# Layer 0's normalization moves into ScalarE's copies of the window sums; one slice's hats are issued earlier; the last product is two operations

## Chip, cores and metric

The kernel runs on all 8 cores of one Trainium2 chip. Each core computes a quarter of the rows of one of the two images of the result. The metric is device time in microseconds (us) of the slowest core; less is better. The kernel before takes 191.85 us (median of three runs, 191.56 to 192.07).

## What is computed

Two residual layers stand one behind the other. Layer 0 samples a normalized image at four learned, fractional places per pixel, mixes the four samples with softmax weights, and multiplies by a 32 x 32 matrix. Its batch norm needs all pixels of both images, so each core computes all of layer 0. Layer 1 is a deformable 3 x 3 convolution on the core's own quarter.

```python
x = x + L0(gn(x))     # B, C, H, W = 2, 32, 64, 64
x = x + L1(gn(x))

def L0(bev):
    offsets = conv2d(bev, offset_w, offset_b)      # 4 places per pixel
    attn = softmax(conv2d(bev, weight_w, weight_b), axis=1)
    sampled = grid_sample_border(bev, base + offsets)
    aggregated = einsum('bkhwd,bkhw->bdhw', sampled, attn)
    y = conv2d(aggregated, proj_w)                 # 1 x 1
    return gelu(batchnorm(y))
```

The norm `gn` has one group per channel: per image and channel it is a scale and a shift. The weights of one pixel's samples add up to 1, so a normalized sample mix is the raw mix times the scale, plus the shift.

## The kernel before

**Layer 0 by windows.** Instead of gathering, the kernel holds a 5 x 5 window of raw pixels around each pixel, and gives each of the 25 taps a weight that is a product of two triangular "hats" and the softmax weight, added over the four places. The pixels go in 32 *pairs* of 128-pixel tiles (`r` = 0 to 31 in the code). Per pair:

- VectorE multiplies windows and weights (`weigh_windows`, L1539, `wprod`, 128 x 1600 elements, in three buffers). For five pairs (6, 12, 15, 20, 23) ScalarE makes the second tile instead, in 25 small operations (`weigh_tile`, L686, `act_prod`) given in pieces of 13 and 12 ahead of time, and VectorE has 128 x 800.
- TensorE transposes and adds the 25 taps in groups of four (`sum_windows`, L989, 14 operations a pair, into `ps_x`). This leaves four partial sums of 32 channels on the 128 partitions.
- After each odd pair ScalarE copies the sums of two pairs to SBUF (`copy_sums0`, L662, `ysumT`, numbered `c` = 0 to 15), and a pair later TensorE multiplies them by the projection (`fold_y`, L1016). Its 128-row matrix also adds the four partial sums. In the last pair the copy is made in halves (L669, L671).

**The norm** of image `b` comes in here in two places: VectorE scales the projection (`scale_fold`, L1570), and a product over 32 rows, the projection with the broadcast shift, opens each of the four banks of the result (`start_y`, L1004; banks 0 to 3, at pairs 3, 11, 9 and 15). All of `fold_y` is added onto it.

**The weights** come in five slices `m` = 0 to 4, from a convolution (`convolve0`, L946; `turn_slice`, L958). For each, VectorE runs twelve small operations (`next_window_weights`, L1476 to L1525) that a table spreads over the pairs. ScalarE's part (`exps0`) stands between: one Exp (L647, which waits for VectorE's logits, L1485), then five Abs (L651) and one Relu (L655), the hats. VectorE's operation 5 (L1498) waits for the Exp, and operation 8 (L1510) for the hats. Slice 4 feeds the pairs from 24 on.

**Order.** Each engine has its instructions in one queue, in the order of the program, and waits at semaphores; nothing is reordered. VectorE, TensorE and ScalarE each have their own loop over the pairs, and what stands at a given pair is said by tables. ScalarE's loop asks the table of VectorE's small operations where `exps0` stands:

```python
OPS_AT.update({CONV_FROM[m] + 6 + k: {m: ops} for m in (3, 4)      # CONV_FROM = {3: 7, 4: 14}
               for k, ops in enumerate((range(0, 5), range(5, 8), range(8, 12)))})
```

so slice 3's is at the head of pair 13 and slice 4's at the head of pair 20. The DMA queues of SyncE and GpSimd have no part in this: layer 0's loads are issued at the start.

**The end of layer 0.** After pair 31 VectorE takes the batch norm's statistics (`y_statistics`, L1565), and layer 1 follows: a table of corners is written to DRAM, and GpSimd gathers from it in 24 indirect transfers (L547) up to near the end.

Of the kernel before, what the change touches and what calls it, by code (L numbers as in the profile page):

```python
# [4 lines left out]
ALU = mybir.AluOpType  # L5
# [8 lines left out]
P = 128  # L14
# [6 lines left out]
GPIX = TT * P  # L21
# [66 lines left out]
               for k, ops in enumerate((range(0, 5), range(5, 8), range(8, 12)))})  # L88
FIRST_ROWS, SECOND_ROWS = (0, 2), (1, 3)
START_Y_AT = {9: 2, 15: 3}  # L90
# [31 lines left out]
def build(nc, x, conv_x, win_x, table_own, table_other, early, middle, later, columns, out):  # L122
    with ExitStack() as ctx:
# [129 lines left out]
        fold_of = [sb(f"fold{b}", [P, C]) for b in range(B)]  # L253
# [68 lines left out]
        win_used = sem("win_used")  # L322
        win_summed = sem("win_summed")
# [9 lines left out]
        fold_scaled = sem("fold_scaled")  # L333
# [269 lines left out]
        def _(act):  # L603
# [52 lines left out]

            def copy_sums0(c):

                act.wait_ge(win_summed, 2 * (c + 1))
                if c >= SUMS:  # L660
                    act.wait_ge(y_mm, Q * (c + 1 - SUMS))
                nc.scalar.activation(ysumT[:, c % SUMS, :], sum_bank[c % 2], ACT.Copy).then_inc(ysumT_copied, 1)  # L662

            def copy_last_sums0():

                c, half = NPAIR // 2 - 1, GPIX // 2
                act.wait_ge(y_mm, Q * (c + 1 - SUMS))
                act.wait_ge(win_summed, 2 * c + 1)
                nc.scalar.activation(ysumT[:, c % SUMS, 0:half], sum_bank[c % 2][:, 0:half], ACT.Copy).then_inc(ysumT_half, 1)  # L669
                act.wait_ge(win_summed, 2 * c + 2)  # L670
                nc.scalar.activation(ysumT[:, c % SUMS, half:GPIX], sum_bank[1 - c % 2][:, half:GPIX],  # L671
                                     ACT.Copy).then_inc(ysumT_copied, 1)
# [43 lines left out]
            def fallback():  # L716

                for n in range(len(AGAIN)):
# [4 lines left out]
                    nc.scalar.activation(ysumT[:, 0, :], sum_bank[0], ACT.Copy).then_inc(again["ysumT_copied"], 1)  # L723
# [97 lines left out]
        def _(pe):  # L821
# [150 lines left out]
            def sum_windows(r):  # L972
# [21 lines left out]
            def start_y(n):  # L994

                pe.wait_ge(fold_scaled, n // 2 + 1)
                pe.wait_ge(affine, AFFINE[0, n // 2])
                if n == 0:
                    pe.wait_ge(middle_in, 16)
                elif n == 1:  # L1000
                    pe.wait_ge(conv_read, 1)
                if n == 2:
                    pe.wait_ge(weights_in[1], 2)
                nc.tensor.matmul(y_bank[n], fold[0:C, :], aff[0:C, n // 2, 1:2].broadcast_to([C, GPIX]), start=True, stop=False)  # L1004

            def fold_y(c, quarters=range(Q)):

                n, i = c // CHUNKS0, c % CHUNKS0
                if c in (0, CHUNKS0):
                    start_y(n)  # L1010
# [23 lines left out]
            for r in range(NPAIR):  # L1034
# [14 lines left out]
                if r in START_Y_AT:  # L1049
                    start_y(START_Y_AT[r])  # L1050
# [9 lines left out]
            def fallback():  # L1060

                for n, (b, g) in enumerate(AGAIN):
# [14 lines left out]
                    if q == 0:  # L1077
                        start_y(j)
                    nc.tensor.matmul(y_bank[j][C * q:C * (q + 1), :], fold_of[b][:], ysumT[:, 0, :], start=False,
# [180 lines left out]
        def _(dve):  # L1260
# [267 lines left out]
            def weigh_windows(r):  # L1528
# [9 lines left out]
                w = ((i - first) * TT + 2 * jp) * WIN  # L1538
                nc.vector.tensor_tensor(  # L1539
# [57 lines left out]
            scale_fold(0)  # L1597
# [4 lines left out]
            for r in range(NPAIR):  # L1602
# [15 lines left out]
                if r == SCALE_AT + 2:  # L1618
                    end_weights(1)
                    scale_fold(1)  # L1620
# [307 lines left out]
```

## Time and profile before

| what | us |
|---|---|
| median of three runs (lowest, highest) | 191.85 (191.56, 192.07) |
| the profiled execution | 193.1 |
| its span, on the slowest core, core 7 | 191.3 |
| spans of the other seven cores | 182.1 to 186.5 |
| core 7: first product of the windows | 20.65 |
| core 7: statistics of the last bank of layer 0 | 112.74 to 113.44 |

The profile is of one execution, and its rows below are of core 7 where nothing else is said. The time of an execution is that of the slowest core, here 1.8 us over its span. Times inside are us from the first instruction. In a row, "idle before" is how long the engine had nothing to do ahead of the first of these instructions, and behind the arrow is what ended it; a row may stand for several instructions (x14), and its duration is then from the start of the first to the end of the last.

### The profile page before, as it was taken

The numbers are of one execution on the slowest core, as the hardware profiler recorded it, in microseconds if no ns is written. First come the engines' busy times: TensorE is split into PE (matmuls) and PEld (weight loads), VectorE is DVE, ScalarE is ACT, GpSimd is POOL, SyncE is SP. The second block draws the span as 40 slices with busy tenths as digits, with TensorE's granted clock in tenths as the row PEclk, the third lists the DMA queues.
The fourth block names the chain that finished last, engine by engine and source line by source line (L and its number), as shares of the span: only waits on it lengthen the run. The fifth ranks groups of instructions, "written<-read, shape, count | busy, mean of one in ns | idle before, by whom it ended". The sixth has DMA issues, their size and how long they took to land.

```text
span 191.3 us, 3291 instructions; the slowest of 8 cores (182.1 to 191.3 us)
## 1 busy us (share of the span) xinstructions
PE 151.2 (79%) x1281; PEld 97.2 (51%) x1281; DVE 138.3 (72%) x242; ACT 71.8 (38%) x219; POOL 31.2 (16%) x34
## 2 busy tenths in 40 slices
PE   7038775965999999985599965999799976987482
PEld 2022364654657945864588952575153433443361
DVE  0242999999966899939969826758598899975710
ACT  3004255660637975698012146255333311100110
POOL 2010000040000000000000001100565544453600
PEclk9999996999999999997569999699999999999958
DMA  5899999993000000000000000034111111011100
GB/s 114 223 322 298 320 340 311 308 324 149 0 0 3 0 0 3 4 2 0 0 3 0 0 3 2 0 109 125 41 31 40 28 27 44 15 27 45 34 26 24
DMA packets 6620, 16.00 MB, mean 84 GB/s; under 512 B 821, under 2 KB 3382, under 8 KB 6471
## 3 DMA queue, kind: packets, MB, share of 16 engines
q1 hardware_dynamic: 5543, 13.81, 23.0%
q0 software_dynamic: 768, 1.57, 3.3%
q10 hardware_dynamic: 288, 0.35, 0.9%
q8 instruction: 12, 0.20, 0.4%
q14 instruction: 9, 0.07, 0.1%
HBM read 14.49 MB, written 1.23 MB: 82 GB/s over the span
## 4 chain that ended last, share of the span: by engine, by line
PE 32%; DVE 20%; DMA 13%; issue 12%; POOL 11%; ACT 7%; SPq 2%; POOLq 0%; DVEq 0%; ACTq 0%
PE ps_x L989 17%; DVE wprod L1539 8%; POOL got L547 5%; DMA win<-table,idx 5%; POOL win L547 5%; ACT act_prod L686 4%; DMA raw_ahead<-in_x 4%; PE ps_pair L946 3%; DMA got<-table,idx 3%; DVE vprod L1514 3%; PE ps_raw L1155 1%; DVE vprod L1519 1%; SPq L492 1%; DMA table<-xc 1%; DVE stats L1574 1%
## 5 line engine op out<-in xcount | busy, mean ns | idle before, releaser
L989 PE MATMUL ps_x<-early,wprod 128*128 128x128 f32 x413 | 55.2, 290 | 12.6 <-DVE wprod L1539 12.5
L989 PEld LDWEIGHTS ps_x<-early,wprod 128*128 128x128 f32 x413 | 47.6, 142 | 21.8 <-DVE wprod L1539 10.6
L1539 DVE TENSOR_TENSOR wprod<-win,wwgt 128x1600 f32<-128x1600 f32 (+1 forms) x32 | 53.0, 1688 | 3.4 <-PE ps_x L989 3.3
L686 ACT ACTIVATE act_prod<-win,wwgt 128x32 f32<-128x32 f32 x125 | 27.5, 308 | 1.6 <-DVE wwgt L1525 1.6
L541 POOL TENSOR_TENSOR aff<-mv,power 128x1 f32<-128x1 f32 x4 | 3.7, 934 | 116.7 <-DVE mv L1290 116.7
L662 ACT ACTIVATE ysumT<-ps_x 128x512 f32<-128x512 f32 x15 | 8.9, 594 | 29.6 <-PE ps_x L989 29.6
L547 POOL DMA_INDIRECT got<-table,idx x12 | 12.7, 1061 | 19.3 <-DMA table<-xc 11.3
L547 POOL DMA_INDIRECT win<-table,idx x12 | 13.4, 1113 | 14.0 <-DMA win<-table,idx 9.4
L946 PE MATMUL ps_pair<-xc,wscaled 128*32 128x512 f32 (+1 forms) x96 | 12.3, 607 | 0.6 <-DMA xc<-in_conv_x 0.6
L1111 PE MATMUL ps_pair<-win 64*64 64x352 f32 x96 | 9.8, 479 | 2.8 <-DVE vprod L1427 1.4
L1111 PE MATMUL ps_later<-win 64*64 64x352 f32 x96 | 9.8, 479 | 0.8 <-issue 0.6
L747 ACT ACTIVATE xc<-ps_x 128x384 f32<-128x384 f32 x4 | 2.0, 492 | 21.0 <-PE ps_x L1138 21.0
L1124 PE MATMUL ps_x<-early,vprod 128*128 128x128 f32 x48 | 7.6, 298 | 2.3 <-DVE vlast L1440 1.9
L1574 DVE BATCH_NORM_STATS2 stats<-raw_ahead 128x6 f32<-128x512 f32 x6 | 3.9, 685 | 7.1 <-DMA raw_ahead<-in_x 7.1
L1124 PEld LDWEIGHTS ps_x<-early,vprod 128*128 128x128 f32 x48 | 5.7, 150 | 6.2 <-DVE vlast L1440 3.5
L1138 PE MATMUL ps_x<-early,prod 128*96 128x128 f32 x32 | 5.6, 301 | 3.8 <-DVE prod L1556 3.8
L1427 DVE TENSOR_TENSOR vprod<-ps_pair,rhat 128x704 f32<-128x704 f32 x8 | 7.1, 883 | 1.7 <-PE ps_pair L1111 1.7
L1138 PEld LDWEIGHTS ps_x<-early,prod 128*96 128x96 f32 x32 | 3.4, 134 | 8.1 <-DVE prod L1556 6.5
L1427 DVE TENSOR_TENSOR vprod<-ps_later,rhat 128x704 f32<-128x704 f32 x8 | 7.1, 886 | 0.4 <-PE ps_later L1111 0.4
L1556 DVE TENSOR_TENSOR prod<-win,wgt 128x384 f32<-128x384 f32 x4 | 2.2, 556 | 6.6 <-DMA win<-table,idx 6.6
L1514 DVE TENSOR_TENSOR vprod<-vprod 128x1600 f32<-128x1600 f32 (+1 forms) x4 | 6.9, 1721 | 0.1
L747 ACT ACTIVATE win<-ps_x 128x384 f32<-128x384 f32 x4 | 2.0, 491 | 13.0 <-PE ps_x L1138 13.0
(183 smaller groups left out, 206.0 us busy)
## 6 DMA issues: line engine op xcount, KB each, us to landing
win<-in_win_x SPq DMA_DIRECT2D x6, 640.0 KB, 17.7
xc<-in_conv_x SPq DMA_DIRECT2D x1, 2112.0 KB, 19.4
win<-in_win_x SPq DMA_DIRECT2D x6, 320.0 KB, 19.3
xc<-in_conv_x SPq DMA_DIRECT2D x1, 1280.0 KB, 11.8
later<-in_later SPq DMA_DIRECT2D x2, 622.0 KB, 24.0
xc<-in_conv_x SPq DMA_DIRECT2D x1, 768.0 KB, 15.2
raw_ahead<-in_x SPq DMA_DIRECT2D x1, 516.0 KB, 15.9
table<-xc SPq DMA_DIRECT2D x1, 468.0 KB
```

The lines of the kernel that those rows point to most:

```text
L547: pool.indirect_dma_start(into[t][:, s * P:(s + 1) * P], None, tab, bass.IndirectOffsetOnAxis(ap=idx[:, slot, k:k + 1], axis=0),).then_inc ...
L662: nc.scalar.activation(ysumT[:, c % SUMS, :], sum_bank[c % 2], ACT.Copy).then_inc(ysumT_copied, 1)
L686: ins = nc.scalar.activation(act_prod[k % 2][:, s * C:(s + 1) * C], win[:, n // 2, at + s * C:at + (s + 1) * C], ACT.Copy, scale=wwgt[:, m ...
L946: last = nc.tensor.matmul(conv_bank[m][32 * j:32 * (j + 1), i0 * P:i1 * P], wscaled[0:P, b, dy, :], rows, start=(dy == 0), stop=(dy == 2))
L989: last = nc.tensor.matmul(bank[0:m, t * P:(t + 1) * P], product[:, at + a:at + a + m], idn[:], start=(q == 0), stop=(q == len(cuts) - 1), ...
L1111: nc.tensor.matmul(ps_dense[n % 2][W * r:W * (r + 1), h * GPIX:h * GPIX + WROWS * C], chat[g % 2][W * h:W * (h + 1), pair, t * P + W * r:t ...
L1124: nc.tensor.matmul(bank[:, P:2 * P], vprod[:, t % 2, r, :], idn[:], start=(r == 0), stop=(r == HALF - 1), is_transpose=True)
L1138: last = nc.tensor.matmul(bank[0:GT * C, 0:P], prod[:, t % 2, q * GT * C:(q + 1) * GT * C], idn[:], start=(q == 0), stop=(q == CORNERS - 1 ...
L1427: nc.vector.tensor_tensor(dst, ps_dense[n % 2][:].rearrange("p (d n) -> p d n", d=2)[:, :, 0:WROWS * C].rearrange("p d (w c) -> p d w c", ...
L1514: made["hats"] = mark(nc.vector.tensor_tensor(square, side[:, N:2 * N, :].unsqueeze(3).broadcast_to([P, N, SIDE, SIDE]), side[:, 0:N, :].u ...
L1539: nc.vector.tensor_tensor(wprod[r % WPRODS][:, 0:tiles * WIN * C].rearrange("p (k n c) -> p k n c", k=tiles, c=C), taps, wwgt[:, m % 2, w: ...
L1574: return nc.vector.bn_stats(stats[:, h, :], raw[:, b, h * GPIX:(h + 1) * GPIX])
```

## The change

Part by part:

- **Norm.** `start_y` is gone, with its waits. ScalarE's copies of the sums change from Copy to Identity with a scale per partition (the norm's scale) and a bias per partition (a quarter of the shift, as four partial sums are added later). VectorE makes that quarter (`share_shift`, 128 x 1) where it scaled the projection (128 x 32). `fold_y` uses the projection as it was loaded and no longer adds onto a bank. The first copy of each image waits for `shift_shared`.
- **Hats.** ScalarE's `exps0` has a table of its own, a pair sooner for slices 2, 3 and 4: pairs 2, 12 and 19.
- **Last product.** Pair 31's product of 128 x 1600 is two of 128 x 800, and TensorE waits for them one by one.

```diff
+EXPS_AT = {0: 1, 2: 2, CONV_FROM[3] + 5: 3, CONV_FROM[4] + 5: 4}
-START_Y_AT = {9: 2, 15: 3}
...
+            def shifted(b):
+
+                return dict(bias=part_shift[:, b:b + 1], scale=aff[:, b, 0:1])
+
             def copy_sums0(c):
...
-                nc.scalar.activation(ysumT[:, c % SUMS, :], sum_bank[c % 2], ACT.Copy).then_inc(ysumT_copied, 1)
+                if c % (2 * CHUNKS0) == 0:
+                    act.wait_ge(shift_shared, c // (2 * CHUNKS0) + 1)
+                nc.scalar.activation(ysumT[:, c % SUMS, :], sum_bank[c % 2], ACT.Identity,
+                                     **shifted(c // (2 * CHUNKS0))).then_inc(ysumT_copied, 1)
...
             for r in range(NPAIR):
-                for m, ops in OPS_AT.get(r, {}).items():
-                    if 2 in ops:
-                        exps0(m)
+                if r in EXPS_AT:
+                    exps0(EXPS_AT[r])
...
-                pe.wait_ge(win_used, r + 1)
+                if r < NPAIR - 1:
+                    pe.wait_ge(win_used, r + 1)
                 for k in range(PAIR):
+                    if r == NPAIR - 1:
+                        pe.wait_ge(tile_weighed if k == 0 else win_used, 1 if k == 0 else r + 1)
...
-            def start_y(n):
-
-                pe.wait_ge(fold_scaled, n // 2 + 1)
-                pe.wait_ge(affine, AFFINE[0, n // 2])
...
-                nc.tensor.matmul(y_bank[n], fold[0:C, :], aff[0:C, n // 2, 1:2].broadcast_to([C, GPIX]), start=True, stop=False)
...
-                    nc.tensor.matmul(y_bank[n][C * q:C * (q + 1), i * P:(i + 1) * P], fold_of[n // 2][:], rows,
-                                     start=False, stop=(i == CHUNKS0 - 1)).then_inc(y_mm, 1)
+                    nc.tensor.matmul(y_bank[n][C * q:C * (q + 1), i * P:(i + 1) * P], fold[:, 0:C], rows,
+                                     start=True, stop=True).then_inc(y_mm, 1)
...
+                if r == NPAIR - 1:
+                    for k in range(PAIR):
+                        one = nc.vector.tensor_tensor(
+                            wprod[r % WPRODS][:, k * WIN * C:(k + 1) * WIN * C].rearrange("p (n c) -> p n c", c=C),
...
+                        one.then_inc(tile_weighed if k == 0 else win_used, 1)
+                    return
...
-            def scale_fold(b):
+            def share_shift(b):
 
                 dve.wait_ge(affine, AFFINE[0, b])
-                nc.vector.tensor_scalar(fold_of[b][:], fold[:, 0:C], aff[:, b, 0:1], None, ALU.mult).then_inc(fold_scaled, 1)
+                nc.vector.tensor_scalar(part_shift[:, b:b + 1], aff[:, b, 1:2], 1.0 / CORNERS, None,
+                                        ALU.mult).then_inc(shift_shared, 1)
```

**ScalarE around slice 4's hats**, pairs 17 to 21: copy 8, the second piece of pair 20 (`act_prod`, 1 + 11 operations), copy 9, the first piece of pair 23 (1 + 12), the Exp and the hats of slice 4 (`wshift`, then `vprod`), copy 10, the second piece of pair 23. Before:

```order
L662 ACTIVATE ysumT<-ps_x 128x512 [waits y_mm,win_summed]
L686 ACTIVATE act_prod<-win,wwgt 128x32 [waits win_summed,window_weights,win_in4]
L686 ACTIVATE act_prod<-win,wwgt 128x32 x11
L662 ACTIVATE ysumT<-ps_x 128x512 [waits y_mm,win_summed]
L686 ACTIVATE act_prod<-win,wwgt 128x32 [waits win_summed,window_weights,win_in4]
L686 ACTIVATE act_prod<-win,wwgt 128x32 x12
L647 ACTIVATE wshift<-wshift 128x64 [waits logit]
L651 ACTIVATE vprod<-vprod,early 128x128 [waits conv_read]
L651 ACTIVATE vprod<-vprod,early 128x128 x4
L655 ACTIVATE vprod<-vprod 128x640 [waits hat_abs]
L662 ACTIVATE ysumT<-ps_x 128x512 [waits y_mm,win_summed]
```

And now:

```order
L669 ACTIVATE ysumT<-ps_x,part_shift,aff 128x512 [waits shift_shared,y_mm,win_summed]
L695 ACTIVATE act_prod<-win,wwgt 128x32 [waits win_summed,window_weights,win_in4]
L695 ACTIVATE act_prod<-win,wwgt 128x32 x11
L648 ACTIVATE wshift<-wshift 128x64 [waits logit]
L652 ACTIVATE vprod<-vprod,early 128x128 [waits conv_read]
L652 ACTIVATE vprod<-vprod,early 128x128 x4
L656 ACTIVATE vprod<-vprod 128x640 [waits hat_abs]
L669 ACTIVATE ysumT<-ps_x,part_shift,aff 128x512 [waits y_mm,win_summed]
L695 ACTIVATE act_prod<-win,wwgt 128x32 [waits win_summed,window_weights,win_in4]
L695 ACTIVATE act_prod<-win,wwgt 128x32 x12
L669 ACTIVATE ysumT<-ps_x,part_shift,aff 128x512 [waits y_mm,win_summed]
```

The Exp and the six hat operations of slice 4 now stand ahead of copy 9 and the 13 pieces of pair 23. For slices 2 and 3 nothing stands between the old place and the new one, so ScalarE's order around them is as it was.

**TensorE at pair 9**, the end of slice 3's convolution (L946), `start_y` of bank 2 (L1004), `fold_y` of copy 3 (L1016) and the first of pair 10. Before:

```order
L946 MATMUL ps_pair<-xc,wscaled 32x512 x4
L1004 MATMUL ps_pair<-aff,middle 128x512 [waits weights_in1,affine,fold_scaled]
L1016 MATMUL ps_later<-ysumT,fold 32x128 [waits ysumT_copied]
L1016 MATMUL ps_later<-ysumT,fold 32x128 x3
L989 MATMUL ps_x<-early,wprod 128x128 [waits win_used,ysumT_copied]
```

And now:

```order
L955 MATMUL ps_pair<-xc,wscaled 32x512 x4
L1025 MATMUL ps_later<-ysumT,middle 32x128 [waits ysumT_copied]
L1025 MATMUL ps_later<-ysumT,middle 32x128 x3
L1001 MATMUL ps_x<-early,wprod 128x128 [waits win_used,ysumT_copied]
L1001 MATMUL ps_x<-early,wprod 32x128
```

One product of 512 columns is gone from between the convolution and the fold; the same happens at pairs 3, 11 and 15.

## Rows read from the trace of the kernel before

**Rows 1.** The page, chain that ended last: shares of the span by line.

```profile
PE ps_x L989 17%; DVE wprod L1539 8%; POOL got L547 5%; DMA win<-table,idx 5%; POOL win L547 5%; ACT act_prod L686 4%; DMA raw_ahead<-in_x 4%; PE ps_pair L946 3%; DMA got<-table,idx 3%; DVE vprod L1514 3%; PE ps_raw L1155 1%; DVE vprod L1519 1%; SPq L492 1%; DMA table<-xc 1%; DVE stats L1574 1%
```

**Rows 2.** Timeline, VectorE: start, us, instructions, [idle before <- releaser].

```profile
58.72 1.83 DVE L1539 TENSOR_TENSOR wprod<-win,wwgt 128x1600 f32<-128x1600 f32 x1 [3.09 <-PE ps_x L989]
...
70.61 7.93 DVE L1539 TENSOR_TENSOR wprod<-win,wwgt 128x1600 f32<-128x1600 f32 x5
...
78.80 0.21 DVE L1485 TENSOR_TENSOR wshift<-ps_later,wsoft 128x64 f32<-128x64 f32 x1
...
79.85 1.83 DVE L1539 TENSOR_TENSOR wprod<-win,wwgt 128x1600 f32<-128x1600 f32 x1 [0.19 <-PE ps_x L989]
84.84 0.22 DVE L1498 TENSOR_REDUCE wsoft<-wshift 128x16 f32<-128x64 f32 x1 [3.16 <-ACT wshift L647]
...
86.13 1.81 DVE L1539 TENSOR_TENSOR wprod<-win,wwgt 128x1600 f32<-128x1600 f32 x1
87.85 0.48 DVE L1510 TENSOR_TENSOR vprod<-vprod 128x320 f32<-128x320 f32 x1
...
91.84 0.98 DVE L1539 TENSOR_TENSOR wprod<-win,wwgt 128x800 f32<-128x800 f32 x1
...
104.08 5.28 DVE L1539 TENSOR_TENSOR wprod<-win,wwgt 128x1600 f32<-128x1600 f32 x3
```

**Rows 3.** Timeline, ScalarE.

```profile
60.62 0.60 ACT L662 ACTIVATE ysumT<-ps_x 128x512 f32<-128x512 f32 x1 [1.41 <-PE ps_x L989]
...
63.87 0.24 ACT L647 ACTIVATE wshift<-wshift 128x64 f32<-128x64 f32 x1
...
77.80 2.64 ACT L686 ACTIVATE act_prod<-win,wwgt 128x32 f32<-128x32 f32 x12
81.31 0.60 ACT L662 ACTIVATE ysumT<-ps_x 128x512 f32<-128x512 f32 x1 [0.86 <-PE ps_x L989]
...
84.56 0.24 ACT L647 ACTIVATE wshift<-wshift 128x64 f32<-128x64 f32 x1
...
87.54 2.64 ACT L686 ACTIVATE act_prod<-win,wwgt 128x32 f32<-128x32 f32 x12
```

**Rows 4.** Timeline, TensorE.

```profile
30.99 3.20 PE L989 MATMUL ps_x<-early,wprod 128*128 128x128 f32 x14 [3.57 <-DVE wprod L1539]
...
55.46 1.12 PE L1004 MATMUL ps_pair<-aff,middle 32*128 32x512 f32 x2
56.51 0.42 PE L1016 MATMUL ps_later<-ysumT,fold 128*32 128x128 f32 x8
...
72.85 1.75 PE L989 MATMUL ps_x<-early,wprod 128*128 128x128 f32 x14
...
88.08 2.72 PE L989 MATMUL ps_x<-early,wprod 128*128 128x128 f32 x14 [2.89 <-DVE wprod L1539]
92.88 1.75 PE L989 MATMUL ps_x<-early,wprod 128*128 128x128 f32 x7 [2.09 <-DVE wprod L1539]
...
108.51 3.28 PE L989 MATMUL ps_x<-early,wprod 128*128 128x128 f32 x28
```

**Rows 5.** Stretches A:B: length, each engine's busy time, granted clock, DMA.

```profile
31.00:34.00 3.00, 3.00 (x14) 2.72 (x14) 2.93 (x5) 1.04 (x5) 0.00 (x0) 0.50 0.93 312
...
96.00:99.30 3.30, 3.30 (x24) 2.70 (x24) 2.10 (x2) 0.60 (x1) 0.00 (x0) 0.57 0.02 5
99.30:102.00 2.70, 2.70 (x31) 2.30 (x29) 2.36 (x4) 0.60 (x1) 0.00 (x0) 1.00 0.00 0
```

**Rows 6.** Stretch 88 to 100 on core 2, then on core 7.

```profile
88.00:100.00 12.00, 10.32 (x90) 8.91 (x89) 11.80 (x12) 2.67 (x9) 0.00 (x0) 0.90 0.01 1
...
88.00:100.00 12.00, 9.83 (x57) 8.38 (x58) 10.26 (x12) 2.78 (x12) 0.00 (x0) 0.57 0.00 1
```

**Rows 7.** ScalarE's groups by line and form: count, busy us, mean ns.

```profile
L662 ACT ACTIVATE ysumT<-ps_x 128x512 f32<-128x512 f32 x15 | 8.9, 594 | 29.6 <-PE ps_x L989 29.6
...
L626 ACT ACTIVATE conv_out<-ps_raw,later 123x512 f32<-123x512 f32 x2 | 1.4, 687 | 3.6 <-PE ps_raw L909 3.6
...
L731 ACT ACTIVATE yq<-ps_later,aff 128x512 f32<-128x512 f32 x1 | 0.8, 778 | 2.7 <-DVE aff L1303 2.7
```

More of the change, by code:

```diff
@@ L252, in build @@
         fin_anew = ysumT[0:C, 0, :]
-        fold_of = [sb(f"fold{b}", [P, C]) for b in range(B)]
+        part_shift = sb("part_shift", [P, B])
         warm = sb("warm", [P, 1])
@@ L322, in build @@
         win_used = sem("win_used")
+        tile_weighed = sem("tile_weighed")
         win_summed = sem("win_summed")
@@ L332, in build @@
         y_stats = sem("y_stats")
-        fold_scaled = sem("fold_scaled")
+        shift_shared = sem("shift_shared")
         gelu = sem("gelu")
@@ L668, in copy_last_sums0 @@
                 act.wait_ge(win_summed, 2 * c + 1)
-                nc.scalar.activation(ysumT[:, c % SUMS, 0:half], sum_bank[c % 2][:, 0:half], ACT.Copy).then_inc(ysumT_half, 1)
+                nc.scalar.activation(ysumT[:, c % SUMS, 0:half], sum_bank[c % 2][:, 0:half], ACT.Identity,
+                                     **shifted(B - 1)).then_inc(ysumT_half, 1)
                 act.wait_ge(win_summed, 2 * c + 2)
                 nc.scalar.activation(ysumT[:, c % SUMS, half:GPIX], sum_bank[1 - c % 2][:, half:GPIX],
-                                     ACT.Copy).then_inc(ysumT_copied, 1)
+                                     ACT.Identity, **shifted(B - 1)).then_inc(ysumT_copied, 1)
             def weigh_tile(r, first, last):
@@ L716, in fallback @@
             def fallback():
-                for n in range(len(AGAIN)):
+                for n, (b, _) in enumerate(AGAIN):
                     act.wait_ge(again["conv_raw"], n + 1)
@@ L722, in fallback @@
                     act.wait_ge(again["turned"], TT * (n + 1))
-                    nc.scalar.activation(ysumT[:, 0, :], sum_bank[0], ACT.Copy).then_inc(again["ysumT_copied"], 1)
+                    nc.scalar.activation(ysumT[:, 0, :], sum_bank[0], ACT.Identity,
+                                         **shifted(b)).then_inc(again["ysumT_copied"], 1)
             def layer1():
@@ L992, in sum_windows, with y_bank_free @@
                 last.then_inc(win_summed, 1)
-            def start_y(n):
-                pe.wait_ge(fold_scaled, n // 2 + 1)
-                pe.wait_ge(affine, AFFINE[0, n // 2])
+            def y_bank_free(n):
                 if n == 0:
@@ L1001, in start_y @@
                     pe.wait_ge(conv_read, 1)
-                if n == 2:
+                elif n == 2:
                     pe.wait_ge(weights_in[1], 2)
-                nc.tensor.matmul(y_bank[n], fold[0:C, :], aff[0:C, n // 2, 1:2].broadcast_to([C, GPIX]), start=True, stop=False)
             def fold_y(c, quarters=range(Q)):
                 n, i = c // CHUNKS0, c % CHUNKS0
-                if c in (0, CHUNKS0):
-                    start_y(n)
+                if i == 0:
+                    y_bank_free(n)
                 pe.wait_ge(ysumT_half if quarters == FIRST_ROWS else ysumT_copied, 1 if quarters == FIRST_ROWS else c + 1)
@@ L1048, in _ @@
                     turn_shifts(1)
-                if r in START_Y_AT:
-                    start_y(START_Y_AT[r])
                 if r >= 3 and r % 2:
@@ L1076, in fallback @@
                     j, q = 2 * b + g % 2, g // 2
-                    if q == 0:
-                        start_y(j)
-                    nc.tensor.matmul(y_bank[j][C * q:C * (q + 1), :], fold_of[b][:], ysumT[:, 0, :], start=False,
+                    nc.tensor.matmul(y_bank[j][C * q:C * (q + 1), :], fold[:, 0:C], ysumT[:, 0, :], start=True,
                                      stop=True).then_inc(again["y_mm"], 1)
@@ L1538, in weigh_windows @@
                 w = ((i - first) * TT + 2 * jp) * WIN
+                if r == NPAIR - 1:
+                    for k in range(PAIR):
+                        one = nc.vector.tensor_tensor(
+                            wprod[r % WPRODS][:, k * WIN * C:(k + 1) * WIN * C].rearrange("p (n c) -> p n c", c=C),
+                            bass.AP(at.tensor, at.offset + k * WPIX, [at.ap[0], [C, WIN], [1, C]]),
+                            wwgt[:, m % 2, w + k * WIN:w + (k + 1) * WIN].unsqueeze(2).broadcast_to([P, WIN, C]), ALU.mult)
+                        one.then_inc(tile_weighed if k == 0 else win_used, 1)
+                    return
                 nc.vector.tensor_tensor(
@@ L1596, in _ @@
             dve.wait_ge(middle_in, 16)
-            scale_fold(0)
+            share_shift(0)
             done = {}
@@ L1619, in _ @@
                     end_weights(1)
-                    scale_fold(1)
+                    share_shift(1)
                 if r in Y_STATS_AT:
```

## The prediction

> **What bounds the kernel now.** I read the page's chain of waits first. Its largest items are TensorE's transposes, VectorE's products and GpSimd's gathers [rows 1]: layer 0 and layer 1 stand one behind the other, and the change touches only layer 0. So I went through the timelines of VectorE, ScalarE and TensorE from 47 us on, asking at each wait who comes last. The reader is to see four things.
>
> From pair 8 to pair 13 TensorE is last: VectorE's product of pair 13 waited 3.09 us for it, since the buffer it writes is read by pair 10's sums, and those stand behind `start_y` of bank 2, at 55.46 [rows 2, 4]. Then the path runs through ScalarE: copy 5 waits for TensorE (60.62), pieces of pair 15 follow, then the Exp and the hats of slice 3 (63.87), and VectorE's weights, so that pair 16 is multiplied at 70.61 [rows 2, 3]. Then VectorE goes on alone to 78.5. Then comes the odd place: VectorE ends pair 21 at 79.85 + 1.83 = 81.68 and stands still until 84.84, because it waits for slice 4's Exp [rows 2]. Its logits had been there since 78.80 + 0.21 = 79.01 [rows 2], but ScalarE's queue had copy 9 (81.31) and 13 pieces of pair 23 ahead of the Exp, which began at 84.56 [rows 3]. Copy 9 itself waited 0.86 us for TensorE, from 80.44 on, with the Exp behind it [rows 3].
>
> That standstill reaches TensorE: it idles 2.89 us before pair 22 and 2.09 us before pair 23, and its clock falls [rows 4]. Pair 22's 14 operations took 2.72 us, where pair 16's took 1.75 [rows 4]; the granted clock was 0.57 of full from 96 to 99.3, mostly the lower level of 1.2 GHz, and 1.00 behind that [rows 5]. From 92.88 on TensorE has no idle time to the end of layer 0 and is the bound there.
>
> **The change, part by part.**
>
> *The four products.* One is 56.51 - 55.46 = 1.05 us [rows 4]. Only the one at pair 9 is on the path. The one at pair 3 lies in VectorE's stretch, the one at pair 11 stands behind the sums that release copy 5, and without the one at pair 15 pair 16's sums (72.85) would wait for VectorE, whose product ends at about 70.61 + 1.8 = 72.4 [rows 2, 4]. So -1.05, and for the other three nothing; if their cover went, 0.4 (72.85 - 72.4) could come from the one at pair 15. The smaller VectorE operation of the norm and the wait for `shift_shared` cost nothing: both images' shifts are there tens of microseconds before copies 0 and 8 ask.
>
> *The copies.* The trace has no Identity with both scale and bias from memory. A Copy of this size takes 594 ns, an Identity with a bias from memory 687, a Gelu with both 778 [rows 7]. So +0.09 to +0.18 us per copy; I take 0.18, as the Gelu has the same two operands. On the path lie copy 5, which is ahead of slice 3's hats, and the last half copy: 2 x 0.18 = +0.36. The others wait for TensorE before and are read a pair later.
>
> *The hats.* For slices 2 and 3 ScalarE's order is the same, so nothing. For slice 4 the Exp can start when ScalarE ends pair 20's second piece, 77.80 + 2.64 = 80.44 even if nothing else got earlier, and end at 80.68 [rows 3]. VectorE asks at 81.68 before, and 1.1 us sooner now (80.6). So the wait goes, all but at most 0.1: 84.84 - 81.72 = -3.12. What is late next? The hats: Exp, hats and copy 10 took 87.54 - 84.56 = 2.98 [rows 3], so the hats are there by 83.4, and VectorE asks for them at 87.85 - 4.2 = 83.65 [rows 2]. What is queued behind the moved work: copy 9 and the pieces of pair 23. Copy 9 ends by 84.1, where TensorE is ready for it at about 83.5 and then has to wait for VectorE in any case. The pieces ended at 87.54 + 2.64 = 90.18 before [rows 3]; the order swaps work without adding to it and fills the 0.86 us hole, so about 89.3 now, and TensorE needs them at 88.7 + 0.8 to 1.6, at its two speeds.
>
> *A small wait* of VectorE for TensorE before pair 21, 0.19 [rows 2], goes too, as TensorE is now further ahead.
>
> So pair 23's product, at 91.84 before, begins at 91.84 - 1.05 + 0.18 - 0.19 - 3.12 = 87.66.
>
> *The last product.* Two operations of 0.98 (pair 23's is that form) against one of 1.83: +0.13 on VectorE [rows 2]. VectorE ended at 104.08 + 5.28 = 109.36 [rows 2]; TensorE began pair 31 at 108.51 + 1.64 = 110.15 [rows 4]. VectorE is 0.8 us early, so I take 0. At most it gives half a product, 0.9, if TensorE gets so fast that VectorE is last.
>
> *The clock.* The two idle times become one, about 3.1 us: pair 22's sums end near 85.5 and pair 23 comes at 88.6. The bounds: from 92.88 to about 98.8 the clock was at its lower level [rows 4, 5]; at the upper one these 6.0 us would be 3.0, so between 0 and -3.0. Nothing excludes a longer slow stretch; that is the rival on the other side. The nearest row is the idle time of 3.57 us before 30.99: one gap, then dense work, 3.20 us at the lower level (0.50 from 31 to 34) and then fast [rows 4, 5]. By it 3.3 us are slow instead of 6.0, which gives -1.35.
>
> **Sum** against the profiled execution: 193.1 - 1.05 + 0.36 - 0.19 - 3.12 - 1.35 = 187.75. The median of the timed runs is 1.25 lower than that execution. How long the clock is low differs by core (0.90 on core 2, 0.57 on core 7 in the same stretch [rows 6]), so part of these 1.25 is the same cost that I have just taken out. Without the clock's term the median gives 191.85 - 4.0 = 187.85. I take 187.4.
>
> **The rivals.**
>
> *The clock gives nothing*: TensorE still idles about 3 us at one place, and stays slow for 6 us as on core 7. For it: core 7 needed that long behind a gap of only 2.09. Then 187.85, or 188.5 where 0.6 more of the copies shows.
>
> *The clock hardly falls*, as on core 2 [rows 6]. Then VectorE is last at the end, and the split product counts: -4.0, less 2 to 3, that is 185.3 to 185.9. Against it: the one gap is longer than either was.
>
> *The copies make ScalarE the bound.* All sixteen grow: 16 x 0.18 = 2.9 us on its queue. If each were on the path: 191.85 - 4.36 + 2.9 = 190.4. For it: the path does run through ScalarE from 60.6 to 70. Against it: the idle times of 1.41 and 0.86 before copies 5 and 9 [rows 3]; a copy that waits for TensorE delays only its own reader. The Trainium skill, page "ScalarE: Activation LUTs", section "What ACT_TABLE_LOAD costs", speaks against the change here: each operand from memory adds some 93 ns, whatever the function. The rows with one and two such operands, 687 and 778 beside 594, agree with it; by the page this rival would be at 190.5, an estimate.
>
> *The hats don't help*: VectorE's wait turns from the Exp to the hats or to copy 9. That needs the Exp to start after 83.5, 3 us later than TensorE and VectorE let it. Then only the product is won, about 191.0.
>
> *Slower than before*: the longer gap puts the clock down and it stays down for the rest of the stage. Pairs 23 to 31 are 9 x 1.64 and five folds, some 16.5 us at full speed. Half speed costs 0.5 us per microsecond of slow time, so the gain of 4.0 is eaten when the slow stretch is 8 us longer than the 6.0 of before; over all of the stage (33 us) it would be 191.85 - 4.0 + 13.5 = 201. In the rows dense work ended the low clock after 3.3 and 6 us [rows 5].
>
> **How the numbers follow.** Forecast 187.4 (within 0.8): 0.54. Clock gives nothing: 0.22. Clock hardly falls: 0.13. Copies: 0.04. Hats don't help: 0.04. Slower: 0.03. The time is that of the likeliest. The range is 185.4 to 189.2: it takes in both cases of the clock, all but the fastest of the second, and some of the copies' cost; outside are the last three and a little of the others, under 0.2. A measurement here can tell about 0.3% (0.6 us) from no change. Faster by more than that: the first three, the copies and most of the fourth, 0.94; within it 0.03; slower 0.03.
>
> **What the profile after would show.** Right: no wait of VectorE for the Exp at pair 21, and pair 23's product near 87.7; copies of 0.78; pair 13 a microsecond sooner; one idle time of TensorE near 3 us before pair 23, then about 3 us at low clock; all of layer 1 earlier by the same amount. Wrong: VectorE waiting for ScalarE at L1510's operation of slice 4, TensorE waiting for copy 9 or for pair 23's pieces, or a low clock beyond 8 us. If layer 0 ends 4 to 6 us sooner and the time does not follow, layer 1's gathers set it.

## The result

The changed kernel takes 183.74 us, median of four runs (182.88 to 184.53). The kernel before took 191.86 in the same comparison (four runs, 191.56 to 192.07). The ratio is 0.9577, 95% interval 0.9517 to 0.9637, a gain of 8.1 us. The forecast was 187.4 with a range from 185.4, so the kernel came out faster than the range held. (Medians are of all runs; the ratios leave disturbed runs out, and the profiled execution of the kernel before, 193.1, counts as a disturbed one.)

Layer 0 did what was forecast on the slowest core; the surplus stands in layer 1. The profiled execution went from 193.1 to 183.39 and its slowest core from 191.3 (core 7) to 181.5 (core 0). Rows of after are of core 0.

VectorE's timeline (start, us, instructions, idle time before and its releaser), answering [rows 2]:

```profile
58.12 1.82 DVE L1552 TENSOR_TENSOR wprod<-win,wwgt 128x1600 f32<-128x1600 f32 x1 [1.90 <-PE ps_x L1001]
...
79.17 1.82 DVE L1552 TENSOR_TENSOR wprod<-win,wwgt 128x1600 f32<-128x1600 f32 x1
80.90 0.21 DVE L1503 TENSOR_REDUCE wsoft<-wshift 128x16 f32<-128x64 f32 x1
...
82.18 1.81 DVE L1552 TENSOR_TENSOR wprod<-win,wwgt 128x1600 f32<-128x1600 f32 x1
...
87.90 0.98 DVE L1552 TENSOR_TENSOR wprod<-win,wwgt 128x800 f32<-128x800 f32 x1
...
102.37 1.89 DVE L1546 TENSOR_TENSOR wprod<-win,wwgt 128x800 f32<-128x800 f32 x2
107.75 0.70 DVE L1578 BATCH_NORM_STATS2 y_sums<-ps_raw 128x6 f32<-128x512 f32 x1 [3.49 <-PE ps_raw L1025]
```

The 3.16 us ahead of slice 4's sum (L1503, L1498 before) are gone; pair 23's product (the 128x800 form) starts at 87.90 instead of 91.84. ScalarE's timeline and its group of copies, answering [rows 3, 7], say why:

```profile
79.83 0.24 ACT L648 ACTIVATE wshift<-wshift 128x64 f32<-128x64 f32 x1
79.98 1.69 ACT L652 ACTIVATE vprod<-vprod,early 128x128 f32<-128x128 f32 x5
81.70 0.74 ACT L656 ACTIVATE vprod<-vprod 128x640 f32<-128x640 f32 x1
82.34 0.76 ACT L669 ACTIVATE ysumT<-ps_x,part_shift,aff 128x512 f32<-128x512 f32 x1
...
86.42 2.65 ACT L695 ACTIVATE act_prod<-win,wwgt 128x32 f32<-128x32 f32 x12
```

```profile
L669 ACT ACTIVATE ysumT<-ps_x,part_shift,aff 128x512 f32<-128x512 f32 x15 | 11.6, 774 | 22.7 <-PE ps_x L1001 22.6
```

The Exp ends at 79.83 + 0.24 = 80.07, 0.8 us before VectorE's sum starts (80.90), with copy 9 behind it; a copy takes 774 ns for 594. The last line is the second piece of pair 23. TensorE's timeline and two stretches (granted clock: the third number from the end), answering [rows 4, 5]:

```profile
84.42 1.75 PE L1001 MATMUL ps_x<-early,wprod 128*128 128x128 f32 x14
88.94 1.76 PE L1001 MATMUL ps_x<-early,wprod 128*128 128x128 f32 x7 [2.78 <-DVE wprod L1552]
90.49 1.70 PE L1001 MATMUL ps_x<-early,act_prod 128*128 128x128 f32 x7
...
92.54 1.75 PE L1001 MATMUL ps_x<-early,wprod 128*128 128x128 f32 x14
```

```profile
88.90:92.50 3.60, 3.56 (x22) 2.93 (x22) 3.60 (x4) 0.44 (x2) 0.00 (x0) 0.53 0.00 0
92.50:107.00 14.50, 14.50 (x153) 12.89 (x149) 11.45 (x10) 3.76 (x6) 0.00 (x0) 1.00 0.01 2
```

There is one idle time where there were two, one pair at nearly half speed, and then the full clock. From 84.2 to 96.2 all eight cores were granted 0.86 of it; before, from 88 to 100, the two cores shown had 0.90 and 0.57 [rows 6].

**Layer 1** is what the forecast left alone. From the last bank's statistics to the end, core 7 before took 191.3 - 112.74 = 78.6 us, core 0 75.5 and the other six 71.8 to 73.5; after, all eight take 70.9 to 73.8. GpSimd's timeline shows most of it. A row is one gather of 32 packets (16 of 4 KB, and 16 of 4 bytes behind them), three make a tile, and GpSimd waits after each third one until its data have landed. The first gather of the second, third and fourth tile of layer 1's second group, before on core 7, then after on core 0:

```profile
164.54 1.34 POOL L547 DMA_INDIRECT win<-table,idx  x1 [3.84 <-DMA win<-table,idx]
...
170.64 1.21 POOL L547 DMA_INDIRECT win<-table,idx  x1 [1.93 <-DMA win<-table,idx]
...
177.96 1.21 POOL L547 DMA_INDIRECT win<-table,idx  x1 [3.65 <-DMA win<-table,idx]
```

```profile
156.83 1.56 POOL L548 DMA_INDIRECT win<-table,idx  x1 [1.88 <-DMA win<-table,idx]
...
162.65 0.94 POOL L548 DMA_INDIRECT win<-table,idx  x1 [1.75 <-DMA win<-table,idx]
...
167.88 1.23 POOL L548 DMA_INDIRECT win<-table,idx  x1 [1.80 <-DMA win<-table,idx]
```

Two of core 7's three waits are twice as long (core 0 before had the same, 3.71 and 3.15; no other core had): (3.84 - 1.88) + (3.65 - 1.80) = 3.8 us on the slowest core. So of the 9.8 us between the spans, 112.74 - 107.75 = 5.0 are layer 0, 3.8 the two late gathers, and 1.0 the rest of layer 1. The DMA view of core 7 shows what is late. Three stretches, 161.3 to 162, 162.1 to 163 and 163 to 163.8 (queue, kind: packets, MB, share of the DMA engines):

```profile
q0 software_dynamic: 30, 0.06, 27.2%
```

```profile
q8 instruction: 1, 0.02, 6.4%
```

```profile
q0 software_dynamic: 2, 0.00, 3.6%
```

Thirty of the gather's 32 packets are there by 162, then comes one packet of 16 KB of the program's own instructions on queue q8, and the last two packets come more than a microsecond after the others. Only then may GpSimd go on.

### The profile page after: what moved, and what is told of

It is laid out like the page before. It is cut to its first block, busy times and chain, and to the rows that moved or that the text cites. A ratio compares the mean times of both kernels' runs of the same rounds, so it can differ in the third digit from the quotient of the medians.

```text
span 181.5 us, 3276 instructions; the slowest of 8 cores (178.4 to 181.5 us)
## 1 busy us (share of the span) xinstructions
PE 144.5 (80%) x1273; PEld 94.8 (52%) x1273; DVE 137.9 (76%) x243; ACT 74.9 (41%) x219; POOL 30.7 (17%) x34
## 4 chain that ended last, share of the span: by engine, by line
DVE 26%; PE 23%; DMA 15%; issue 14%; POOL 11%; ACT 7%; SPq 2%; POOLq 0%; DVEq 0%; ACTq 0%
PE ps_x L1001 14%; DVE wprod L1552 11%; DMA xc<-in_conv_x 7%; POOL got L548 6%; POOL win L548 5%; DMA win<-table,idx 4%; ACT act_prod L695 3%; DMA got<-table,idx 3%; DVE vprod L1519 3%; PE ps_pair L955 2%; DVE vprod L1524 1%; PE ps_raw L1160 1%; DVE stats L1588 1%; DMA table<-xc 1%; SPq L493 1%
## 5 line engine op out<-in xcount | busy, mean ns | idle before, releaser
L1001 PE MATMUL ps_x<-early,wprod 128*128 128x128 f32 x413 | 54.2, 287 | 10.4 <-DVE wprod L1552 10.4
L1001 PEld LDWEIGHTS ps_x<-early,wprod 128*128 128x128 f32 x413 | 47.1, 141 | 19.0 <-DVE wprod L1552 9.4
L1552 DVE TENSOR_TENSOR wprod<-win,wwgt 128x1600 f32<-128x1600 f32 (+1 forms) x31 | 51.3, 1684 | 2.1 <-PE ps_x L1001 1.9
L669 ACT ACTIVATE ysumT<-ps_x,part_shift,aff 128x512 f32<-128x512 f32 x15 | 11.6, 774 | 22.7 <-PE ps_x L1001 22.6
L1129 PE MATMUL ps_x<-early,vprod 128*128 128x128 f32 x48 | 6.9, 281 | 1.9 <-DVE vlast L1445 1.9
L1129 PEld LDWEIGHTS ps_x<-early,vprod 128*128 128x128 f32 x48 | 5.2, 141 | 5.7 <-DVE vlast L1445 4.1
L1001 PE MATMUL ps_x<-early,act_prod 128*128 128x128 f32 (+1 forms) x35 | 5.5, 304 | 1.8 <-ACT act_prod L695 1.8
L1445 DVE TENSOR_TENSOR vprod<-vprod 128x640 f32<-128x640 f32 x8 | 6.6, 825 | 0.3
```

What stands on the lines that cost most here:

```text
L1001: last = nc.tensor.matmul(bank[0:m, t * P:(t + 1) * P], product[:, at + a:at + a + m], idn[:], start=(q == 0), stop=(q == len(cuts) - 1), ...
L1129: nc.tensor.matmul(bank[:, P:2 * P], vprod[:, t % 2, r, :], idn[:], start=(r == 0), stop=(r == HALF - 1), is_transpose=True)
L1445: nc.vector.tensor_tensor(rows[:, t % 2, 0:half, :], rows[:, t % 2, 0:half, :], rows[:, t % 2, HALF:WROWS, :], ALU.add).then_inc(v_added, 1)
L1552: nc.vector.tensor_tensor(wprod[r % WPRODS][:, 0:tiles * WIN * C].rearrange("p (k n c) -> p k n c", k=tiles, c=C), taps, wwgt[:, m % 2, w: ...
```

## The experiments

Two questions: which part of the change made layer 0's gain, and did the change remove the late gathers, or did the first measurement merely meet them? Each comparison ran the kernel before on the same chip; the four below are on four chips (e1 to e4, e5 to e8, e9 to e12, e13 to e15). Theory F is that the place of the instruction transfers in TensorE's program decides; T is that chip and moment do.

**Eight dummies more, eight fewer.** At its start TensorE runs nine dummy matmuls in an idle time; the change took 8 matmul instructions out of its program (1281 to 1273), and the dummies can give them back.

```diff
-WARM = (10, 9)
+WARM = (10, 17)    # after;  before: (10, 1)
```

> The changed kernel with eight more dummy matmuls in TensorE's idle time at the start (17 for 9), so that TensorE's program is as long as before. Two theories for the 3.7 us that layer 1 won, beyond layer 0's 4. Theory F (fetch): the program's own instructions come in transfers of 16 KB on queue q8, tied to the place in TensorE's program; before, two of them fell into the last gather of a tile on cores 0 and 7 (GpSimd's waits of 3.1 to 3.8 us instead of 1.8 to 1.95), and the change, with 8 matmuls fewer, moved them to another place. Then the late gathers come back: 186.5 to 187.5 us, with one or two gather waits over 3 us in layer 1's second group of the slowest core, and the q8 transfers lie against the gathers as before. Theory T (time): layer 1 is shorter because it starts at another moment, or by chance: 183.7 +- 0.8 and no such wait.

Measured: 183.0 us (182.77 to 185.62), no gather wait over 2.5 us. F's number fell.

> The kernel before with eight dummy matmuls fewer in TensorE's idle time at the start (1 for 9), nothing else. Theory F (fetch): the q8 transfers move against the gathers by as much as in the change, no gather wait over 2.2 us is left on the slowest core: 188 us (191.85 - 3.7). Theory T (time): layer 0 is the same and so is the rest: 191.85 +- 0.6. If TensorE's early clock falls without the dummies, layer 0 is longer by up to 2 us in both; then the gathers' waits decide, not the time.

Measured: 191.09 (189.12 to 192.11), though no gather wait in the second group was over 2.4 us. Here the slowest core was late by the clock: 0.57 from 88 to 100 us. And the kernel before took 188.64 on this chip (13 runs, 186.48 to 191.23; the ratio 1.0107, 0.9903 to 1.0311, settles nothing): 191.85 was no fixed point, and every expectation that started from it was off by 3.

**Hats alone, and the change without them.** The edit of the first, with `EXPS_AT` as in the change; the second is the changed kernel with the same lines the other way.

```diff
-                for m, ops in OPS_AT.get(r, {}).items():
-                    if 2 in ops:
-                        exps0(m)
+                if r in EXPS_AT:
+                    exps0(EXPS_AT[r])
```

> The kernel before with the earlier hats alone (EXPS_AT); the norm stays in the fold and the four products, the last product stays whole, TensorE's program is unchanged. Prediction's terms: -3.12 for VectorE's wait for slice 4's Exp and most of -1.35 for the clock, so layer 0 ends 3 to 4.4 us sooner. Theory F: TensorE's program is the same, so late gathers stay where they were: 187.5 to 188.9. Theory T: a layer 1 that starts 3 to 4 us sooner is also shorter by itself: 184.5 to 185.5, without gather waits over 2.2 us in its second group.

Measured: 183.88, that is 4.8 under the kernel before on this chip by the medians and 4.0 by the ratio, 0.9789 (0.9659 to 0.9919); no late gather. F's and T's numbers both stood on 191.85 and say nothing.

> The changed kernel with the Exps back where they were before (a pair later); the norm in the copies and the split product stay. By the prediction's terms layer 0 loses 3.12 (VectorE's wait for slice 4's Exp) and up to 1.35 (clock) again. Theory F: TensorE's program stays the changed one, so no late gather comes back: 183.7 + 3.1 to 4.4 = 186.8 to 188.1. Theory T: layer 1 starts as late as before, and its late gathers come back as well: 190 to 192.

Measured: 187.57, 1.1 under the kernel before by the medians and 1.8 by the ratio, 0.9903 (0.9817 to 0.9989); no late gather, as F had it, and inside F's 186.8 to 188.1. The two timelines of VectorE, of hats alone (core 1) and of the change without them (core 2):

```profile
81.24 0.21 DVE L1498 TENSOR_REDUCE wsoft<-wshift 128x16 f32<-128x64 f32 x1
...
88.25 0.98 DVE L1539 TENSOR_TENSOR wprod<-win,wwgt 128x800 f32<-128x800 f32 x1
```

```profile
84.75 0.22 DVE L1504 TENSOR_REDUCE wsoft<-wshift 128x16 f32<-128x64 f32 x1 [3.34 <-ACT wshift L648]
...
91.77 0.99 DVE L1553 TENSOR_TENSOR wprod<-win,wwgt 128x800 f32<-128x800 f32 x1
```

The wait goes with the hats and comes back without them, and pair 23 with it.

**Both kernels again.** No edit.

> The changed kernel itself once more, on one chip with many runs of the kernel before, since in the last job the kernel before took 188.64 us (186.5 to 191.2) and not 191.85: what is the ratio there? If the gain is the prediction's layer 0 (5.35 in the profile, 4.45 in the forecast): 183.3 to 184.2 against 188.6, a gain of 4.5 to 5.4. If the first measurement's 8.1 us is the change's own: 180.5.

Measured: 184.54 against 188.30 of the kernel before (17 runs, 186.16 to 191.81): ratio 0.9798 (0.9692 to 0.9905), a gain of 3.8 us.

> The kernel before itself, for a second profile of all its cores. Theory C (clock): what makes one of its cores several us longer than the mean of the cores is a low clock in pairs 22 to 31, for 3 us on some cores and 10 on others; then the longest core has low clock for 7 us or more between 80 us and the last bank's statistics, and the gathers' waits are 1.7 to 2.5 us everywhere. Theory F: it is two late gathers in layer 1, with waits over 3 us on the longest core.

Measured: 187.87, no gather wait over 2.5 us. The two longest cores, 0 and 5, were both granted 0.57 of the clock from 88 to 100 us and ended layer 0 last, at 112.69 and 113.34. So theory C (the clock) holds for this profile, F doesn't.

**TensorE kept busy in its idle times**, in the kernel before and in the changed one.

```diff
+WARM_AT = {22: 6, 23: 4}     # after: {23: 6}
...
+                if r in WARM_AT:
+                    keep_warm(WARM_AT[r], ps_tab[1])
                 sum_windows(r)
```

> The kernel before with dummy matmuls in TensorE's two idle times: six ahead of pair 22's sums, four ahead of pair 23's, into a bank that is free there. VectorE's wait for slice 4's Exp stays. Theory C: the clock no longer falls there, so no core has low clock for more than 3.5 us from 80 us to the last statistics; the layer ends 0.5 to 1 us sooner on the mean core and 1.5 to 2 on the slow ones, and the time, which is the slowest core's, falls by 1 to 2.5 us. If the clock has no part in the spread between the cores: within 0.5 of the kernel before, or slower by the dummies' own time, up to 1.3 us.

Measured: 188.71, ratio 1.0054 (1.0012 to 1.0097), no gain. Layer 0 ended at 110.77 in the mean of the cores; the three profiles of the kernel before have 111.32, 111.70 (the one on this chip) and 110.83, so the 0.9 us gained on the one of this chip is within what that kernel differs from itself. And five of eight cores now had a gather wait of 2.9 to 3.5 us, and first to last gather grew from 41.25 (e6) to 43.15. That was not expected, and it brought F back in another form: a longer program, more late gathers.

> The changed kernel with six dummy matmuls ahead of pair 23's sums, in the one idle time of 2.8 us that is left. If TensorE with its 3.4 us of low clock still sets the end of layer 0: up to 1 us faster than the changed kernel. If VectorE's products set it (from pair 23's product to the last statistics it was 19.85 us on seven of eight cores): within 0.4 us of the changed kernel.

Measured: 183.97 against 184.54 of the changed kernel, no difference by their spread. TensorE's and VectorE's timelines, core 0:

```profile
85.63 1.24 PE L846 MATMUL ps_pair<-idle 128*128 128x512 bf16 x5
88.34 0.98 PE L1002 MATMUL ps_x<-early,wprod 128*128 128x128 f32 x7 [1.47 <-DVE wprod L1555]
```

```profile
87.31 0.98 DVE L1555 TENSOR_TENSOR wprod<-win,wwgt 128x800 f32<-128x800 f32 x1
...
106.26 0.70 DVE L1581 BATCH_NORM_STATS2 y_sums<-ps_raw 128x6 f32<-128x512 f32 x1 [2.97 <-PE ps_raw L1026]
```

The clock stays up (half a pair in 0.98 us for 1.76), and from pair 23's product to the statistics it is 18.95 us for 19.85. One core had a late gather (3.29).

**A longer program, at the start alone.**

```diff
-WARM = (10, 9)
+WARM = (10, 19)    # before
```

> The kernel before with ten more dummy matmuls in TensorE's idle time at the start (19 for 9): TensorE's program is as long as in e7_before_kept_busy, but layer 0's work stands as before. Theory F (the place of the instruction transfers in TensorE's program decides whether a gather is late): as in e7, gather waits of 2.3 to 3.5 us in layer 1's second group on most cores, first to last gather 43 us on the mean core for 41.25, and with layer 0 unchanged 1.5 to 2.5 us slower than the kernel before on the same chip. Theory T (the late gathers of e7 came from layer 1's starting at another moment or from the dummies in layer 0): as before, within 0.6 us, waits of 1.7 to 2.5 us.

Measured: four of eight cores with waits of 3.1 to 3.4 us, layer 0 as before; 189.30 against 188.83, ratio 1.0043 (1.0003 to 1.0084). F holds for the gathers; its price of 1.5 to 2.5 us was too high.

**The split, and slice 4 alone.** In the first the last product is one operation again (the `if r == NPAIR - 1` parts of the change taken out), in the second:

```diff
-                    if 2 in ops:
+                    if 2 in ops and m != 4:
                         exps0(m)
+                if r == CONV_FROM[4] + 5:
+                    exps0(4)
```

> The changed kernel with the last product in one operation again. The prediction put the split at nothing as long as TensorE is last at the end, and at up to 0.9 us where VectorE is: so between equal and 0.9 us slower than the changed kernel; from pair 23's product to the last statistics 19.85 us or up to 20.75.

Measured: 183.94; from pair 23 to the statistics 19.85 on core 0, as in the changed kernel. The split is worth nothing that can be measured.

> The kernel before with the Exp and hats of slice 4 alone a pair sooner; those of slices 2 and 3 stay. The prediction gives slice 4 the whole gain of the hats (3.1 us, and the clock's part) and slices 2 and 3 nothing: then as e3_before_hats_sooner, pair 23's product near 88.3 and the time 3.5 to 4.5 us under the kernel before. If slice 3's earlier hats had a part in it: less than that, by as much as pair 16's product is later than in e3.

Measured: 185.39 (183.35 to 186.60) against 188.83; pair 23 at 88.33 in the mean of the cores, and at 88.35 with all the hats sooner. Slice 4 is the whole of what the hats gain.

**Kept busy, program no longer than the changed kernel's.** As e8, with `WARM = (10, 3)`.

> The changed kernel with six dummy matmuls ahead of pair 23's sums, as in e8_after_kept_busy, and six fewer at the start (3 for 9), so that TensorE's program is as long as the changed kernel's from pair 23 on. Theory F: no late gather (e8 had one core with waits of 2.8 and 3.3), layer 0 from pair 23's product to the last statistics 18.95 as in e8, so 0.5 to 1 us faster than the changed kernel in the mean of its cores. Theory T: as e8, some core with a late gather, no gain over the changed kernel.

Measured: no late gather, pair 23 to the statistics 18.96, cores 179.6 us in the mean for 180.2 and 180.7 of the two measurements of the changed kernel; but the time is 183.98. What the mean core wins is not seen in the slowest.

**Still longer, half the step, and the kernel before a third time.** `WARM = (10, 29)` in the changed kernel, `(10, 14)` in the kernel before.

> The changed kernel with twenty more dummy matmuls in TensorE's idle time at the start (29 for 9), about as long a program for TensorE as that of e9_before_10_more. Theory F (the place of the instruction transfers decides): late gathers as in e9, waits of 3.1 to 3.5 us at the last tile on several cores, first to last gather 42.5 to 43.5 us in the mean of the cores, and 0.8 to 1.5 us slower than the changed kernel (180.2 in the mean of the cores). Theory T (chip and moment): as the changed kernel, waits of 1.7 to 2.5 us, 180.2 +- 0.5. Twenty dummies take 8.6 us at the lower clock; where TensorE's idle time at the start is not that long, layer 0 is later and its pair 23 tells by how much.

Measured: four of eight cores with waits of 2.9 to 3.4, layer 0 no later; 185.07 us, 180.2 in the mean of the cores. One of them, core 1, on GpSimd and in the stretches 162 to 162.9 and 163.3 to 164.2:

```profile
164.92 1.21 POOL L548 DMA_INDIRECT win<-table,idx  x1 [3.38 <-DMA win<-table,idx]
```

```profile
q0 software_dynamic: 30, 0.06, 23.1%
q8 instruction: 1, 0.02, 6.5%
```

```profile
q0 software_dynamic: 2, 0.00, 3.2%
```

> The kernel before with five more dummy matmuls at the start (14 for 9), half of the step to e9_before_10_more. Theory F: the instruction transfers lie between those of the kernel before (no late gather in its second profile) and of e9 (five cores): late gathers on one to five cores, 184.2 to 185.0 in the mean of the cores. Theory T: as the kernel before, 184.2 +- 0.3, no late gather.

Measured: 188.43 against 189.33, ratio 0.996 (0.9906 to 1.0014), 183.8 in the mean, no late gather. F's middle step isn't there.

> The kernel before once more, for a third profile of all its cores on this chip. If late gathers came with its program they would be there on one or two cores as in the first profile (waits over 3 us); by the two profiles so far, one has them and one doesn't. The time: 187 to 189 without them, 190 to 192 with them on the slowest core.

Measured: 186.56, one core with a wait of 2.97 us.

**The late gathers of all 17 profiles** (a wait of 2.8 us or more in the second group):

| matmul instructions of TensorE | profiles | cores with a late gather |
|---|---|---|
| 1273: changed (2), e2, e4, e10, e12 | 6 | 0 of 48 |
| 1279 to 1286: before (3), e1, e3, e8, e11, e14 | 8 | 4 of 64 |
| 1291 to 1293: e7, e9, e13 | 3 | 13 of 24 |

The chip is not the cause: on each of the last three chips the long programs had 5, 4 and 4 cores with a late gather, and all other profiles there 1, 0 and 1. Each of the 20 late waits has a q8 transfer that starts 0.4 to 1.5 us after GpSimd ended the last gather instruction of the tile. Outside the first profile this was always 0.4 to 1.05 us, and of the second group's waits that are not late none has a transfer in that window. In the first group ten waits of 1.7 to 1.9 us have one at 0.94 to 1.05 us, so its start alone does not decide. What does can be read from the packets: in each of the 20 one packet of 4 KB starts within 0.04 us of the end of the q8 transfer, and the last one of 4 bytes some 0.4 us behind it; in those ten all 32 packets had started before. In the second profile of the kernel before, core 4, the stretches 158.4 to 159.05 and 159.05 to 160.5 show how little is between: all 32 packets were there when the transfer came, and the wait was 1.72 us.

```profile
q0 software_dynamic: 32, 0.07, 34.8%
```

```profile
q8 instruction: 1, 0.02, 5.3%
```

So a late gather is a meeting of two transfers; the length of TensorE's program moves the one against the other. (That q8 carries TensorE's instructions is inferred from this; no row says it.) At the length of the kernel before it is rare (2, 0 and 1 of eight cores in three profiles), at the changed one it was not met.

## Why the prediction was wrong

VectorE's marks in layer 0, us from the first product of the windows, mean of the eight cores:

| kernel | pair 13 | pair 16 | pair 21 | pair 23 | last statistics |
|---|---|---|---|---|---|
| before (first profile) | 38.24 | 50.15 | 59.39 | 71.40 | 91.03 |
| before again (e6) | 38.23 | 50.13 | 59.37 | 71.37 | 91.44 |
| hats alone (e3) | 38.27 | 50.18 | 59.42 | 68.17 | 87.50 |
| norm and split alone (e4) | 36.94 | 49.03 | 58.54 | 70.72 | 90.55 |
| changed | 36.91 | 49.01 | 58.31 | 67.06 | 86.89 |
| changed, TensorE kept busy (e8) | 36.90 | 48.99 | 58.28 | 67.02 | 85.98 |

*The norm*: right. -1.33 at pair 13 and -1.08 at pair 21, forecast -1.05 with the copies' +0.18 and -0.19 behind it, -1.06.

*The copies*: right, 774 ns, so +0.18. The Trainium skill, page "ScalarE: Activation LUTs", section "What ACT_TABLE_LOAD costs", gives 93 ns for each operand from memory; by the rows two cost 774 - 594 = 180 ns, and the two agree. They did not make ScalarE the bound.

*The hats*: right. -3.16 on VectorE; nothing became late in their place: the second piece of pair 23 ended at 86.42 + 2.65 = 89.07 (forecast 89.3), and TensorE needed it at 90.49. Pair 23 stands 4.34 us sooner, forecast 4.18.

*The last product*: right, nothing.

*The clock*: the shape was right (one idle time of 2.78, about 3.6 us at 0.53), the size only for a slow core. From pair 23's product to the last statistics core 7 took 112.74 - 91.84 = 20.90, and core 0 now 19.85: -1.05, forecast -1.35. In the mean of the cores it was 19.63 and is 19.83: nothing.

*The rivals.* That the clock gives nothing is true of the mean core, and would have given 187.85; none of them reaches the time measured.

*Layer 1, the step that failed.* "All of layer 1 earlier by the same amount" took it that core 7's layer 1 was as long as it has to be. It held 3.8 us of late gathers on two tiles, which the forecast left standing without a reason; the second profile of the kernel before has a late gather on no core and the third one of 2.97 us. The prediction named layer 1's gathers only as what might hide a gain. The late gathers stood in the trace of before: its chain of waits ended on core 7, whose layer 1 was 3 us and more longer than on any other core, and I read only layer 0 there. Taken off as well they make 187.4 - 3.8 = 183.6 of the forecast; 183.74 was measured. That these lie so close is in part luck: the 187.4 has a term for the clock that the mean core did not show, and the 3.8 is of one execution.

*The base, a second error.* The sum was taken off 191.85 as if that were the kernel's own level. In the four later comparisons, on four chips, the kernel before took 188.30 to 189.33. Beside it on one chip the change gained 3.8 us (0.9692 to 0.9905 as a ratio), for which the forecast was 4.45; the cores' spans say the same, 184.2 to 184.4 in the mean before (four chips) and 180.2 and 180.7 after. So the 8.1 us of the first comparison are about 4 of the change and about 4 of the kernel before's own level in that comparison.

**What stays open.** Only the profiled execution of the first comparison shows its gathers. That its timed runs, 191.56 to 192.07, had late gathers on their slowest core as well fits their level and their closeness, but is not shown; nor why that comparison would have met them each time, and the others seldom. Of the 60 runs of the kernel before in the four later comparisons four took 191.5 us or more; of the first comparison's all did, so they are hardly a draw from the same spread, and the record has neither their chip nor their cores' spans. A chip on which this kernel is slower by itself is a rival that no run excludes; against it stands that the other seven cores of that profile took 184.1 us in the mean, as on the later chips. And late gathers on half of the cores cost little: e9 lost 0.5 us by the medians (0.8 by the ratio), and e13 is 0.5 and 1.3 us over the two measurements of the changed kernel, neither of them taken beside it. A late gather costs its own core 1 to 2 us, and the time only where that core is the slowest. That the change took the late gathers away for good is not shown either: e1 and e3, with 1281 matmul instructions, had none.

## To carry to other kernels

Before a sum is taken off a measured time, compare the slowest core with the others stage by stage: what only that core has, in a stage that the change does not touch, may be no part of the kernel's level and be gone in the next build. A wait in a queue is won by moving the awaited work ahead of what delays it, as the hats here: most of what the change gained was one move of seven instructions by one pair. And one comparison can hold a second cause; repeat both kernels on other chips before believing nearly twice the forecast.

## What was not expected of the hardware

A transfer of the program's own instructions can hold up data. The page counts 12 packets, 0.20 MB, on queue q8 in the kernel before, 16 KB each; one takes 0.9 to 1.5 us. Where one began ahead of a gather's last packet of 4 KB, that packet started only at the transfer's end, the last of the 32 started 0.4 to 1.7 us after the thirtieth, and GpSimd's wait rose from about 1.8 us to between 2.9 and 3.8. Ten dummy matmuls in an idle time some 150 us earlier were enough to bring that about on half of the cores. The Trainium skill, page "Runtime: NRT & Kernel Launch", section "Instruction fetch mechanics", says that instructions come in blocks of 16 KiB while the engine executes, at a cost that is mostly hidden. The size agrees with the rows. Hidden it was for TensorE, which after the change was busy 14.50 of the 14.50 us from 92.5 to 107 with two such transfers in them, but not for the gathers.

Six dummy matmuls (the row shows five, 1.24 us) in an idle time of some 3 us kept the granted clock at 1.00 from 87 to 91 us where without them it was 0.53 for the 3.6 us after.
